# Attention block with quantised feed-forward: the first stage in another order

## The chip, the cores and the metric

The kernel runs on the eight cores of one Trainium2 chip. Each core has its own engines: TensorE (PE in the profile), VectorE (DVE), ScalarE (ACT), GpSimd (POOL), and SyncE (SP), on whose queue the transfers are issued. Every engine works through its own list of instructions in order, and waits on semaphores for the others. The metric is the device time in microseconds (us) of the slowest core.

## The reference

```python
mod = (silu(c) @ wmod).reshape(1, 6, 1, -1)          # sa, ca, ga, sb, cb, gb
h = layernorm(x) * (1 + ca) + sa                      # x: 2048 tokens x 512
k, q, v = (einsum('ihd,bpd->biph', W, h) for W in (W_K, W_Q, W_V))   # 16 heads x 128
scores = einsum('biph,biqh->biqp', k, q)              # causal mask, / sqrt(128), softmax
z = einsum('biqp,biph->biqh', softmax(scores), v)
x = x + ga * einsum('df,bqf->bqd', W_O, z_flat)
h = layernorm(x) * (1 + cb) + sb
x = x + gb * rmsnorm(ffn(h))                          # FP4 weights, silu(gate) * up
```

`ga` and `gb` are first kept away from zero. Only the first lines matter for the change: the normalised tokens `h`, their scale `1 + ca` and shift `sa`, and the queries, keys and scores of the first two heads.

## The kernel before, in words

Each core holds 256 query rows (every eighth row of x) and works on all 2048 tokens as keys. Tokens come in blocks: block 0 is the core's own 256 rows, blocks 1 to 4 are 512 tokens each. For each block VectorE takes the statistics (`block_statistics`), VectorE normalises the even tiles and ScalarE the odd ones (`normalise_even`, `normalise_odd`), TensorE transposes them into PSUM (`turn_tokens`, "the turn of block B" below), ScalarE evicts them with scale and shift as the float16 high part (`modulate_hi`), VectorE evicts them in float32 (`modulate`), and GpSimd subtracts the two to get the low part (`tokens_lo`). Every product is made of three float16 matmuls, high by high, high by low, low by high (`split_matmul`, lines 73 to 75).

The scale and shift are two 512-wide columns of silu(c) @ wmod. VectorE multiplies and sums four chunks of weights for each of four pieces (2 sections by 2 halves, one transfer each) into `wm_sum`, then TensorE sums over partitions with a matrix of ones (`first_columns`). A bound on the tokens (`bound_of_columns`, `bound_of_tokens`, `token_scales`) sets the scales of all evictions.

Heads go in eight pairs (groups 0 to 7). Each pair has a score phase (S) and a value phase (V) of 16 key tiles. In S, TensorE makes tile k's scores in one of two `ps_s` banks, ScalarE copies them to SBUF (`copy_scores`), and VectorE keeps the running maximum (`maxima`). Tiles 0 to 7 use keys of that pair (`own_keys`, job "kk"), tiles 8 to 15 multiply the tokens themselves with queries taken to token space (`key_space`, job "qp"). In V the maxima are turned and spread (jobs "turn" and "spread"), VectorE subtracts them (`shift`), ScalarE takes exponentials, GpSimd sums them; TensorE meanwhile makes the next pair's queries ("q"), keys and the rest. The tables `S_JOBS_FIRST`, `V_JOBS_FIRST` and so on say behind which tile a job stands, and `X_BANK` which of the four banks it takes: a job waits until the one before it in its bank is evicted (`spare_bank`).

The weights of each matrix (Q, K, V of a pair) are scaled by a power of two. For it ScalarE takes squares (`square`), TensorE sums them (job "norm"), VectorE makes the scale (`weight_scales`, `scales`), and GpSimd scales the weights and splits them in three instructions (`split_weight`); the slot is then free for a later load on SP's queue. TensorE transposes the keys' weights (job "kt") and ScalarE copies them (`keys_weight_copy`).

All lists are written by hand; before the loops over pairs stands the first stage, which the change is about, together with the S phase of pair 0 (`first_scores`).

## Time and profile before

| what | value |
|---|---|
| median of 2 runs | 633.32 us (632.96 to 633.68) |
| profiled execution, its own time | 634.98 us |
| its span, slowest core | 633.3 us (eight cores: 629.7 to 633.3) |
| PE busy | 545.8 us (86%) |
| DVE, ACT, POOL busy | 422.0, 347.7, 303.0 us |
| mean granted TensorE clock of the slowest core | 0.937 |

Times in rows are in us from the start of the span, on core 0 unless said. A row of the timeline gives start, duration, engine, line, operation, output <- inputs, shape and count, and in brackets how long the engine was idle before it and what ended that. PE rows overlap, since matmuls are pipelined: the step from one start to the next is what a matmul costs.

### The profile page before, as it was taken

The page shows a single profiled execution, that of the slowest core. Times are in us where ns is not written, and L with a number is a line of the kernel's source. Part 1 is how long each engine was busy: PE and PEld are TensorE (multiplying, and loading weights), DVE is VectorE, ACT ScalarE, POOL GpSimd, SP SyncE. Part 2 cuts the span into 40 slices and gives each one's busy share as a digit, 9 for nine tenths or more (in the row PEclk, how much of TensorE's full clock was granted, in tenths as well). Part 3 has the DMA queues.
Part 4 walks back from the last instruction along what each step waited for, and adds up shares of the span by engine and source line. Part 5 has one row for each costly group of instructions (what it writes and reads, how often), then busy time and mean ns, then how long its engine had stood idle before and what let it go on. Part 6 is the DMA issues. An engine that isn't in the chain of part 4 may idle for free.

```text
span 633.3 us, 13431 instructions; the slowest of 8 cores (629.7 to 633.3 us)
## 1 busy us (share of the span) xinstructions
PE 545.8 (86%) x5165; PEld 444.4 (70%) x5165; DVE 422.0 (67%) x906; ACT 347.7 (55%) x742; POOL 303.0 (48%) x307
## 2 busy tenths in 40 slices
PE   1557575698999999999999999999999897965996
PEld 1445364378779779777877988797796765963884
DVE  4667864483884697588668649876765753456885
ACT  3545765865764665575465557545551433343775
POOL 0232339473457158256725815662450345472772
PEclk9857877799999999999999999999999898878899
DMA  7930005103004002200300310110052300000000
GB/s 213 295 122 0 2 2 127 54 35 69 2 2 133 3 2 68 67 2 23 109 5 2 97 62 1 36 34 2 1 168 67 101 1 1 1 2 1 1 2 34
DMA packets 19871, 30.81 MB, mean 49 GB/s; under 512 B 4192, under 2 KB 6752, under 8 KB 19808
## 3 DMA queue, kind: packets, MB, share of 16 engines
q1 hardware_dynamic: 19808, 29.96, 16.3%
q8 instruction: 41, 0.67, 0.4%
q14 instruction: 22, 0.18, 0.1%
HBM read 29.43 MB, written 0.52 MB: 47 GB/s over the span
## 4 chain that ended last, share of the span: by engine, by line
PE 77%; DVE 9%; ACT 5%; issue 3%; POOL 3%; DMA 2%; SPq 0%; DVEq 0%; POOLq 0%; ACTq 0%
PE ps_x L73 10%; PE ps_x L75 9%; PE ps_x L74 9%; PE ps_s L73 6%; PE ps_s L74 6%; PE ps_s L75 6%; PE ps_u L73 5%; PE ps_u L75 5%; PE ps_u L74 5%; PE ps_s L873 2%; DMA w_raw<-in_w_all 2%; PE ps_u L657 2%; PE ps_u L786 1%; DVE wm_sum L1348 1%; PE ps_x L640 1%
## 5 line engine op out<-in xcount | busy, mean ns | idle before, releaser
L1887 POOL TENSOR_TENSOR acc<-acc,score 128x480 f32<-128x480 f32 (+14 forms) x120 | 94.9, 791 | 80.8 <-ACT score L1090 73.5
L1469 DVE TENSOR_TENSOR prob_lo<-score,prob_hi 128x512 f16<-128x512 f32 (+15 forms) x128 | 83.9, 656 | 20.6 <-ACT score L1090 20.6
L1074 ACT ACTIVATE score<-ps_s,q_back 128x512 f32<-128x512 f32 (+15 forms) x128 | 59.2, 486 | 50.5 <-PE ps_s L753 50.3
L1089 ACT ACTIVATE prob_hi<-score 128x512 f16<-128x512 f32 (+15 forms) x128 | 54.1, 423 | 41.5 <-DVE score L1463 22.3
L73 PE MATMUL ps_x<-wv_hi,hT_hi 128*128 128x256 f16 x256 | 69.7, 272 | 1.9 <-DVE vv_last_lo L1443 1.9
L1463 DVE TENSOR_TENSOR score<-score,ps_u 128x512 f32<-128x512 f32 (+15 forms) x128 | 53.9, 426 | 24.0 <-PE ps_u L786 24.0
L75 PE MATMUL ps_x<-wv_hi,hT_lo 128*128 128x256 f16 x256 | 69.7, 272 | 0.0
L74 PE MATMUL ps_x<-wv_lo,hT_hi 128*128 128x256 f16 x256 | 69.7, 272 | 0.0
L1454 DVE TENSOR_TENSOR ps_u<-ps_u,score 128x480 f32<-128x480 f32 (+14 forms) x105 | 45.1, 429 | 36.8 <-ACT score L1074 34.2
L1884 POOL TENSOR_SCALAR acc<-score 128x512 f32<-128x512 f32 x8 | 5.4, 675 | 120.8 <-ACT score L1090 120.8
L1090 ACT ACTIVATE score<-score 128x512 f32<-128x512 f32 (+15 forms) x128 | 53.6, 418 | 0.0
L73 PE MATMUL ps_s<-qp_hi,hT_hi 128*128 128x256 f16 (+7 forms) x256 | 49.5, 228 | 1.1 <-ACT score L1074 1.1
L74 PE MATMUL ps_s<-qp_lo,hT_hi 128*128 128x256 f16 (+7 forms) x256 | 49.1, 226 | 0.0
L75 PE MATMUL ps_s<-qp_hi,hT_lo 128*128 128x256 f16 (+7 forms) x256 | 49.0, 226 | 0.0
L73 PE MATMUL ps_u<-prob_hi,rows 128*128 128x256 f16 (+7 forms) x256 | 48.9, 229 | 0.0
L74 PE MATMUL ps_u<-prob_lo,rows 128*128 128x256 f16 (+7 forms) x256 | 48.6, 228 | 0.0
L75 PE MATMUL ps_u<-prob_hi,rows 128*128 128x256 f16 (+7 forms) x256 | 48.3, 228 | 0.0
L1062 ACT ACTIVATE vv_hi<-ps_x,v_evict 128x512 f16<-128x512 f32 x28 | 19.2, 687 | 47.9 <-PE ps_x L75 47.9
L73 PE MATMUL ps_x<-hT_hi,wt_hi 128*128 128x512 f16 x100 | 37.9, 379 | 0.7 <-DVE qp_lo L1437 0.7
L75 PE MATMUL ps_x<-hT_hi,wt_lo 128*128 128x512 f16 x100 | 37.9, 379 | 0.0
L74 PE MATMUL ps_x<-hT_lo,wt_hi 128*128 128x512 f16 x100 | 37.9, 379 | 0.0
L1443 DVE SCALAR_TENSOR_TENSOR vv_lo<-ps_x,v_evict,vv_hi 128x512 f16<-128x512 f32 x28 | 20.9, 748 | 25.0 <-ACT vv_hi L1062 25.0
(287 smaller groups left out, 1798.4 us busy)
## 6 DMA issues: line engine op xcount, KB each, us to landing
w_raw<-in_w_all SPq DMA_DIRECT2D x32, 512.0 KB, 4.0
x_in<-in_x SPq DMA_DIRECT2D x2, 1024.0 KB, 10.5
wm<-in_w_mod SPq DMA_DIRECT2D x4, 512.0 KB, 13.0
xr<-in_x SPq DMA_DIRECT2D x2, 1024.0 KB, 15.4
wm_a<-in_w_mod SPq DMA_DIRECT2D x2, 1024.0 KB, 7.9
wm_b<-in_w_mod SPq DMA_DIRECT2D x2, 1024.0 KB, 9.1
gu_words<-in_gu_packed SPq DMA_DIRECT2D x1, 704.0 KB, 6.8
x_mine<-in_x_own SPq DMA_DIRECT2D x1, 512.0 KB, 6.3
```

The costliest lines, as they stand in the source:

```text
L73: nc.tensor.matmul(dst, stat[0], mov[0], start=start, stop=False)
L74: nc.tensor.matmul(dst, stat[0], mov[1], start=False, stop=False)
L75: return nc.tensor.matmul(dst, stat[1], mov[0], start=False, stop=stop)
L1062: nc.scalar.activation(v_store(0, g)[:, 2 * part:2 * part + 2, :].rearrange("p t n -> p (t n)"), x_bank(("vv", g, part)), ACT.Copy, scale= ...
L1074: nc.scalar.activation(tile_view(score, k), s_bank(n, k), ACT.Copy, scale=q_back[:, g % 2:g % 2 + 1]).then_inc(s_copied, 1)
L1089: nc.scalar.activation(prob[0][:, at], score[:, at], ACT.Exp).then_inc(p_hi, 1)
L1090: nc.scalar.activation(score[:, at], score[:, at], ACT.Exp).then_inc(e_ready, 1)
L1443: stt(out=lo, in0=x_bank(("vv", g, part)), scalar=v_evict[:, 0:1], in1=hi, op0=ALU.mult, op1=ALU.subtract).then_inc(vv_lo, 1)
L1454: tt(here[:, :, STEP * k:], here[:, :, STEP * k:], tile_view(score, k), ALU.max).then_inc(top_step, 1)
L1463: tt(tile_view(score, k), tile_view(score, k), top_bank()[:, :, STEP * k:], ALU.subtract).then_inc(shifted, 1)
L1469: tt(prob[1][:, at], score[:, at], prob[0][:, at], ALU.subtract).then_inc(p_lo, 1)
L1887: tt(acc[:, :, STEP * k:], acc[:, :, STEP * k:], tile_view(score, k), ALU.add).then_inc(acc_step, 1)
```

## The change

- On VectorE `normalise_even(1)` stands ahead of the first `weight_scales(-2)`. The sums of the condition are made section by section: the running sum lies in PSUM (left half of bank 1) and only the last of four steps writes `wm_sum`; the second weight scale stands between the two sections.
- TensorE waits for all 16 steps before `first_columns`. The transposes of the keys' weights are taken apart: the high part before, the low part behind the columns.
- Block 1 is modulated in one piece, and "kk" 0 and 1 follow directly behind the queries, in banks 2 and 3, on TensorE. "qp" 0 and 1 move behind score tile 3, "kk" 3 behind the turn of block 3.
- The turns of blocks 2, 3, 4 stand behind score tiles 1, 3, 9 (before: ahead of tile 0, behind 3, behind 7).
- "norm" of pair 0 moves from tile 11 to tile 6, `scales(0)` on VectorE from the end of the phase to between maxima 7 and 8, and GpSimd splits Q of pair 1 ahead of the low parts of block 4 instead of behind them.

```diff
-S_JOBS_FIRST = {3: [("kk", 2), ("kk", 3)], 11: [("norm", 0)]}
+S_JOBS_FIRST = {3: [("qp", 0), ("qp", 1), ("kk", 2), ("kk", 3)], 6: [("norm", 0)]}
...
-FIRST_WEIGHTS = [("norm", -2, 0), ("norm", -1, 0), ("kt", 0, 0), ("kt", 0, 1)]
-FIRST_QUERIES = [("hb", 0, 0), ("hb", 0, 1), ("q", 0, 0), ("q", 0, 1), ("qp", 0, 0), ("qp", 0, 1), ("kk", 0, 0), ("kk", 0, 1)]
-TURN_AFTER = {3: 3, 7: 4}
+FIRST_JOBS = [("norm", -2, 0), ("norm", -1, 0), ("kt", 0, 0), ("cols", 0, 0), ("hb", 0, 0), ("kt", 0, 1), ("hb", 0, 1), ("q", 0, 0), ("q", 0, 1),
+              ("kk", 0, 0), ("kk", 0, 1)]
+FIRST_BANKS = [0, 0, 0, 1, 1, 0, 1, 0, 1, 2, 3]
+TURN_AFTER = {1: 2, 3: 3, 9: 4}
...
 def x_sequence():
...
-    seq = FIRST_WEIGHTS + [("cols", 0, 0)] + FIRST_QUERIES
+    seq = list(FIRST_JOBS)
...
 def bank_numbers():
...
-    given = {}
+    given = dict(zip(FIRST_JOBS, FIRST_BANKS))
...
-SCORES_FROM = [X_AT[("q", 0, 0)]] + [max(X_AT[j] for k in range(KT) for j in pe_jobs(i, "V", k) if j in X_AT) + 1 for i in range(G)]
+SCORES_FROM = [len(FIRST_JOBS)] + [max(X_AT[j] for k in range(KT) for j in pe_jobs(i, "V", k) if j in X_AT) + 1 for i in range(G)]
...
-            if X_BANK[n] >= 2:
+            if X_BANK[n] >= 2 and n < SCORES_FROM[0]:
+                pe.wait_ge(h_f32, DC)
+            elif X_BANK[n] >= 2:
...
-                    pe.wait_ge(wm_step, DC * (2 * s + a * 2 // DC + 1))
-                    last = nc.tensor.matmul(bank[:, s * DC + a:s * DC + a + 1], wm_sum[:, s, chunk(a)], ones[:, 0:1], start=True,
+                    pe.wait_ge(wm_step, 4 * DC)
+                    at = D // 2 + s * DC + a
+                    last = nc.tensor.matmul(bank[:, at:at + 1], wm_sum[:, s, chunk(a)], ones[:, 0:1], start=True,
...
-            if g and k < 2 and last_in_bank(g, 2 + k) is not None:
+            if k < 2 and last_in_bank(g, 2 + k) is not None:
...
         def other_jobs(i, phase, k):
...
-                do(job)
+                if job != ("kk", 0, 3):
+                    do(job)
...
-        do(FIRST_WEIGHTS[0])
+        do(FIRST_JOBS[0])
...
-        for job in FIRST_WEIGHTS[1:]:
+        do(FIRST_JOBS[1])
+        do(FIRST_JOBS[2])
+        first_columns()
+        for job in FIRST_JOBS[4:]:
...
-        first_columns()
-        for job in FIRST_QUERIES:
-            do(job)
-        for c in range(DC):
-            turn_tokens(2, c)
...
+                if (i, k) == (0, 3):
+                    do(("kk", 0, 3))
...
+        square("Q", 0)
...
-        square("Q", 0)
...
+        modulate_hi(0, 0)
+        modulate_hi(0, 1)
...
-        for n in range(DC):
-            modulate_hi(0, n)
-        modulate_hi(1, 0)
-        modulate_hi(1, 1)
+        modulate_hi(0, 2)
+        modulate_hi(0, 3)
+        for c in range(DC):
+            modulate_hi(1, c)
...
-        modulate_hi(1, 2)
...
-        modulate_hi(1, 3)
-        key_space_hi(0, 0)
-        key_space_hi(0, 1)
...
+        roots(2)
...
-        def tokens_hi(B):
-            roots(B)
-            normalise_odd(B)
+        normalise_odd(2)
...
         def first_scores():
-            tokens_hi(2)
+            copy_scores(0, 0)
+            copy_scores(0, 1)
...
-            for k in range(4):
-                copy_scores(0, k)
-            tokens_hi(3)
+            copy_scores(0, 2)
+            copy_scores(0, 3)
+            key_space_hi(0, 0)
+            key_space_hi(0, 1)
+            square("Q", 1)
+            roots(3)
+            normalise_odd(3)
...
-            own_keys_hi(0, 3)
+            square("K", 1)
...
-            for k in range(4, 8):
+            own_keys_hi(0, 3)
+            copy_scores(0, 4)
+            copy_scores(0, 5)
+            square("V", 0)
+            roots(4)
+            normalise_odd(4)
+            for k in range(6, 10):
...
-            for m, g in (("Q", 1), ("K", 1), ("V", 0)):
-                square(m, g)
-            tokens_hi(4)
...
-            for k in range(8, KT):
+            for k in range(10, KT):
...
-        def condition_times_weights():
-            for s in range(2):
-                for half in range(2):
-                    at = slice(half * D // 2, (half + 1) * D // 2)
-                    step = DC * (2 * s + half)
-                    dve.wait_ge(mod_half[s][half], 16)
-                    for c in range(DC):
-                        scalar = c_silu[:, c:c + 1]
-                        if c == 0:
-                            ts(wm_sum[:, s, at], wm[:, s, 0, at], scalar, None, ALU.mult).then_inc(wm_step, 1)
-                        else:
-                            dve.wait_ge(wm_step, step + c)
-                            stt(out=wm_sum[:, s, at], in0=wm[:, s, c, at], scalar=scalar, in1=wm_sum[:, s, at], op0=ALU.mult,
-                                op1=ALU.add).then_inc(wm_step, 1)
+        def condition_times_weights(s, half):
+            at = slice(half * D // 2, (half + 1) * D // 2)
+            step = DC * (2 * s + half)
+            here = x_bank(("cols", 0, 0))[:, 0:D // 2]
+            dve.wait_ge(mod_half[s][half], 16)
+            if step:
+                dve.wait_ge(wm_step, step)
+            ts(here, wm[:, s, 0, at], c_silu[:, 0:1], None, ALU.mult).then_inc(wm_step, 1)
+            for c in range(1, DC):
+                dve.wait_ge(wm_step, step + c)
+                stt(out=wm_sum[:, s, at] if c == DC - 1 else here, in0=wm[:, s, c, at], scalar=c_silu[:, c:c + 1], in1=here,
+                    op0=ALU.mult, op1=ALU.add).then_inc(wm_step, 1)
...
+        normalise_even(1)
...
-        normalise_even(1)
+        dve.wait_ge(silu_ready, 1)
+        condition_times_weights(0, 0)
+        condition_times_weights(0, 1)
...
-        dve.wait_ge(silu_ready, 1)
-        condition_times_weights()
+        condition_times_weights(1, 0)
+        condition_times_weights(1, 1)
...
-        bank = x_bank(("cols", 0, 0))
+        bank = x_bank(("cols", 0, 0))[:, D // 2:D // 2 + 2 * DC]
...
-        modulate(1, 0)
-        modulate(1, 1)
+        for c in range(DC):
+            modulate(1, c)
...
-        modulate(1, 2)
...
-        modulate(1, 3)
-        key_space_lo(0, 0)
-        key_space_lo(0, 1)
...
+        block_statistics(2)
+        own_keys_lo(0, 0)
+        own_keys_lo(0, 1)
+        normalise_even(2)
...
         def first_scores():
-            block_statistics(2)
-            own_keys_lo(0, 0)
-            own_keys_lo(0, 1)
-            normalise_even(2)
+            maxima(0, 0)
+            maxima(0, 1)
...
-            maxima(0, 0)
-            maxima(0, 1)
+            maxima(0, 2)
+            maxima(0, 3)
+            key_space_lo(0, 0)
+            key_space_lo(0, 1)
...
-            own_keys_lo(0, 3)
...
-            maxima(0, 2)
-            maxima(0, 3)
+            own_keys_lo(0, 3)
...
+            scales(0)
+            maxima(0, 8)
+            maxima(0, 9)
...
-            for k in range(8, KT):
+            for k in range(10, KT):
...
-            scales(0)
...
+            if B == len(BLOCKS) - 1:
+                split_weight(("Q", 1))
...
         for i in range(G + 1):
...
-                split_weight(job)
+                if job != ("Q", 1):
+                    split_weight(job)
...
```

The order of three engines at the places the prediction speaks of follows. First VectorE, from the statistics of block 1 to the columns; `ps_x<-wm,c_silu,ps_x` is a running sum in PSUM. Before:

```order
L1296 TENSOR_SCALAR vare<-mv 128x4
L1382 TENSOR_SCALAR norms<-ps_x 128x1
...
L1316 TENSOR_SCALAR xn<-x_in,mv,rstd 128x512 x2
L1382 TENSOR_SCALAR norms<-ps_x 128x1
...
L1345 TENSOR_SCALAR wm_sum<-wm,c_silu 128x256
L1348 SCALAR_TENSOR_TENSOR wm_sum<-wm,c_silu,wm_sum 128x256 x3
```

Changed:

```order
L1305 TENSOR_SCALAR vare<-mv 128x4
...
L1325 TENSOR_SCALAR xn<-x_in,mv,rstd 128x512 x2
L1389 TENSOR_SCALAR norms<-ps_x 128x1
...
L1352 TENSOR_SCALAR ps_x<-wm,c_silu 128x256
L1355 SCALAR_TENSOR_TENSOR ps_x<-wm,c_silu,ps_x 128x256 x2
L1355 SCALAR_TENSOR_TENSOR wm_sum<-wm,c_silu,ps_x 128x256
L1352 TENSOR_SCALAR ps_x<-wm,c_silu 128x256
L1355 SCALAR_TENSOR_TENSOR ps_x<-wm,c_silu,ps_x 128x256 x2
L1355 SCALAR_TENSOR_TENSOR wm_sum<-wm,c_silu,ps_x 128x256
L1389 TENSOR_SCALAR norms<-ps_x 128x1
```

The tokens no longer stand behind the first weight scale, nor the first section of the sums behind the second. Then GpSimd, at the end of the first score phase; `hT_lo` are the low parts of the tokens, four instructions a block. Before:

```order
L1876 TENSOR_TENSOR hT_lo<-h_140,hT_hi 128x512 x16
L1847 TENSOR_SCALAR w_raw<-w_raw,w_scale 128x1024
L1849 TENSOR_SCALAR wq_hi<-w_raw 128x1024
L1851 TENSOR_TENSOR wq_lo<-w_raw,wq_hi 128x1024
L1847 TENSOR_SCALAR w_raw<-w_raw,w_scale 128x1024
```

Changed:

```order
L1886 TENSOR_TENSOR hT_lo<-h_140,hT_hi 128x512 x12
L1857 TENSOR_SCALAR w_raw<-w_raw,w_scale 128x1024
L1859 TENSOR_SCALAR wq_hi<-w_raw 128x1024
L1861 TENSOR_TENSOR wq_lo<-w_raw,wq_hi 128x1024
L1886 TENSOR_TENSOR hT_lo<-h_140,hT_hi 128x512 x4
L1857 TENSOR_SCALAR w_raw<-w_raw,w_scale 128x1024
```

The last block's low parts now stand behind the split of Q. Last ScalarE, from the end of block 3 to that of block 4, changed list only (before, all three squares and the turned block 4 stood between the copies of tiles 7 and 8):

```order
L1054 ACTIVATE kk_hi<-ps_x,k_evict 128x512
L1079 ACTIVATE score<-ps_s,q_back 128x384
L1079 ACTIVATE score<-ps_s,q_back 128x352
L1025 ACTIVATE square_junk,squares<-w_raw 128x1024
L984 ACTIVATE std<-vare 128x4
L993 ACTIVATE xn<-xr,nmr,rstd 128x512 x2
L1079 ACTIVATE score<-ps_s,q_back 128x320
L1079 ACTIVATE score<-ps_s,q_back 128x288
L1079 ACTIVATE score<-ps_s,q_back 128x256
L1079 ACTIVATE score<-ps_s,q_back 128x224
L1007 ACTIVATE hT_hi<-ps_u,cols 128x512 x4
```

The copies of tiles 6 to 9 now stand between the normalised block 4 and its eviction.

## Rows read from the trace of the kernel before

**Rows 1.** The page: its head, and TensorE and its clock in 40 slices.
```profile
span 633.3 us, 13431 instructions; the slowest of 8 cores (629.7 to 633.3 us)
PE   1557575698999999999999999999999897965996
...
PEclk9857877799999999999999999999999898878899
```
**Rows 2.** Windows: length, busy time by engine, PEclk, DMA share, GB/s.
```profile
180.00:300.00 120.00, 118.27 (x1256) 97.93 (x1253) 86.58 (x179) 71.00 (x163) 65.33 (x63) 1.00 0.12 37
```
**Rows 3.** Timeline of PE, then DVE, where pair 0 goes from S to V.
```profile
92.96 0.63 PE L777 MATMUL ps_s<-ident,top 128*128 128x128 f32 x4 [0.44 <-DVE top L1454]
98.51 0.37 PE L73 MATMUL ps_s<-hq_hi,wq_hi 128*128 128x256 f16 x1 [4.93 <-POOL wq_lo L1851]
...
103.43 0.69 DVE L1463 TENSOR_TENSOR score<-score,ps_u 128x512 f32<-128x512 f32 x1 [8.29 <-PE ps_u L786]
```
**Rows 4.** Timeline of POOL there.
```profile
84.07 4.69 POOL L1876 TENSOR_TENSOR hT_lo<-h,hT_hi 128x512 f16<-128x512 f32 x4 [7.72 <-DVE h L1327]
93.90 1.14 POOL L1847 TENSOR_SCALAR w_raw<-w_raw,w_scale 128x1024 f32<-128x1024 f32 x1 [5.13 <-issue]
...
96.25 2.12 POOL L1851 TENSOR_TENSOR wq_lo<-w_raw,wq_hi 128x1024 f16<-128x1024 f32 x1
```
**Rows 5.** Timeline of DVE, first stage up to the columns.
```profile
22.40 0.16 DVE L1382 TENSOR_SCALAR norms<-ps_x 128x1 f32<-128x1 f32 x1 [4.68 <-PE ps_x L673]
...
25.47 3.26 DVE L1348 SCALAR_TENSOR_TENSOR wm_sum<-wm,c_silu,wm_sum 128x256 f32<-128x256 f32 x3
...
30.86 1.52 DVE L1348 SCALAR_TENSOR_TENSOR wm_sum<-wm,c_silu,wm_sum 128x256 f32<-128x256 f32 x3
33.49 0.16 DVE L1633 COPY cols<-ps_x 128x4 f32<-128x4 f32 x1 [1.11 <-PE ps_x L630]
```
**Rows 6.** Timeline of ACT, then PE, first stage.
```profile
16.84 1.52 ACT L988 ACTIVATE xn<-x_in,nmr,rstd 128x512 f32<-128x512 f32 x2 [1.82 <-DVE nmr L1310]
...
26.41 1.02 ACT L1037 ACTIVATE wt_lo<-ps_x 128x1024 f16<-128x1024 f16 x1
...
32.44 1.02 PE L630 MATMUL ps_x<-ones,wm_sum 128*128 128x1 f32 x4 [0.81 <-DVE wm_sum L1348]
...
39.39 0.37 PE L73 MATMUL ps_x<-hq_hi,wq_hi 128*128 128x256 f16 x1 [3.08 <-POOL hq_lo L1876]
...
56.21 3.64 PE L657 MATMUL ps_u<-ident,xn 128*128 128x128 f32 x16 [3.45 <-DVE xn L1316]
...
68.64 1.91 PE L657 MATMUL ps_u<-ident,xn 128*128 128x128 f32 x16
81.24 3.65 PE L657 MATMUL ps_u<-ident,xn 128*128 128x128 f32 x16 [7.50 <-DVE xn L1316]
```
**Rows 7.** Timeline of DVE, S phase of pair 0 and behind it.
```profile
46.61 1.57 DVE L1437 SCALAR_TENSOR_TENSOR qp_lo<-ps_x,k_evict,qp_hi 128x512 f16<-128x512 f32 x2
...
61.43 2.46 DVE L1289 BATCH_NORM_STATS2 stats<-xr 128x6 f32<-128x512 f32 x4
...
64.29 0.42 DVE L1451 COPY top<-score 128x512 f32<-128x512 f32 x1
64.81 0.66 DVE L1454 TENSOR_TENSOR top<-top,score 128x480 f32<-128x480 f32 x1
...
73.12 2.22 DVE L1454 TENSOR_TENSOR top<-top,score 128x448 f32<-128x448 f32 x2
...
136.62 0.67 DVE L1454 TENSOR_TENSOR ps_u<-ps_u,score 128x480 f32<-128x480 f32 x1
```
**Rows 8.** The chain of waits: one matmul of 512 columns each.
```profile
47.80 0.21 PE ps_x L74
...
115.94 0.43 PE ps_s L74
```
**Rows 9.** Transfers by line: count, KB each, us to landing.
```profile
wm<-in_w_mod SPq DMA_DIRECT2D x4, 512.0 KB, 13.0
```

## The prediction

> **What bounds the kernel now.** I read the page first: the span is 633.3 us, and TensorE is busy nine tenths in nearly every slice from the eleventh to the thirty-third, but only one to eight tenths in the ten before [rows 1]. A window of the steady part has it busy 118.3 of 120 us at full clock [rows 2]. The change touches nothing behind pair 0, and every later transfer and job hangs on work of the stage before it, so a shift at the start of pair 0's value phase should arrive at the end in full. I take as its mark VectorE's first subtraction of the maxima, at 103.43 [rows 3]. What can be won lies ahead of it.
>
> Two waits there matter. VectorE stands 4.68 us for the second weight sum before it begins the sums of the condition, and the columns are ready only at 33.49 [rows 5]. And TensorE, having turned the maxima at 92.96, waits 4.93 us for the low part of Q of pair 1 [rows 3]: GpSimd splits it from 93.90 to 98.37, since its scale comes behind all maxima on VectorE [rows 4]. The spread of the maxima stands behind those queries on TensorE, so the whole value phase waits. The profiled execution took 634.98 us with a span of 633.3, the median of the two runs is 633.32; I work the change out against the span and take the difference from the median, as the 1.7 us around the span should stay.
>
> **The head, up to the queries.** ScalarE's part of block 1 waited 1.82 us for VectorE, which stood behind the first weight scale [rows 6]. With the block ahead of the scale it goes 1.4 us earlier, and so the turn of block 1 and the second weight sum: about 21.0 for 22.40 [rows 5]. The first section of the sums now fills the time until then. Its pieces must have landed; the four transfers took 13.0 us in the middle [rows 9] and were issued between 4.4 and 8.1, so the last lands at about 21, and it is read at about 24. A piece costs 1.87 us (0.35 and 1.52, [rows 5]). The third piece then starts at 21.0 + 0.85 = 21.85 and the fourth ends at 25.7, with 0.1 for each piece as below.
>
> One of twelve steps is 1.75 us too long before (3.26 for three, where three others take 1.52 [rows 5]), while GpSimd's subtraction runs. An output and an input in PSUM go with only one operand in SBUF; the eviction from PSUM with GpSimd busy beside it kept 0.79 for 512 columns (1.57 for two [rows 7]), while two operands from SBUF took 2.22 for two maxima [rows 7]. So I expect this stall to go. What PSUM itself costs: a maximum of 480 columns took 0.67 with PSUM as input and output and 0.66 with both in SBUF [rows 7]; so nothing for the twelve steps. The four first multiplies have one input and one output; no row shows that form with 256 columns into PSUM. I take 0.1 for each: at least 0, at most 0.35, a doubling. This term is 0.4 us, at most 1.4.
>
> The Trainium skill (VectorE: DVE Perf Modes, the TRN2 errata) gives VectorE a fixed 120 cycles for a PSUM source against 58 for SBUF, at 0.96 GHz; as an estimate by it the twelve steps would cost 65 ns more each, 0.8 us in all, and the time would be 629.3 instead of the forecast below. The pair of maxima speaks against that.
>
> TensorE now waits for all sixteen steps and then makes eight column sums in a row: two times 1.02 [rows 6] instead of once, 1.0 us more. The columns are then at 27.8 for 33.49: 5.7 us earlier. But the copy of the transposed weights' low part (1.02 us [rows 6], before done well ahead) now stands in ScalarE's list between the second and third eviction of block 0, behind a transpose that waits for the bound on TensorE. It costs 1.2 us on the path. The queries start 4.5 us earlier, at 34.9 for 39.39 [rows 6].
>
> **From the queries to block 2.** The token-space queries ran from 44.5 to 47.4 between queries and keys; they leave this place, so keys of pair 0 end 2.9 us earlier still. The turn of block 2 comes at 48.8 for 56.21 [rows 6]: 7.4 us earlier. Block 1 in one piece costs nothing: its low parts take 4.69 us on GpSimd, as block 4's [rows 4], follow block 0's last at 34.9 and are done at 39.6, and the queries end at 40.0. If they weren't, TensorE would wait for that difference.
>
> **From block 2 to block 4 it is given back.** Evicting block 2 takes 5.2 us from its turn (56.21 to 61.43, [rows 6, 7]). Then, in VectorE's new list: statistics of block 3 (2.9, from 61.43 to the next work at 64.29), two maxima (1.2, by the 0.66 of one), the first low part of the token-space queries (0.79) [rows 7]. "kk" 2 needs the bank of those queries, so only here can it start, 10.1 us after the turn, TensorE having idled over 5 us. Before, such an idle left the clock low: the turns behind 3.45 and 7.50 us of idleness took 3.64 and 3.65, the one inside work 1.91 [rows 6]; a matmul of 512 columns 0.43 for 0.21 [rows 8]. So its twelve take 5.1 us, and the turn of block 3 comes 15.2 us after that of block 2 instead of 12.4: only 4.6 us ahead of before.
>
> From there: turn (1.9), "kk" 3 (12 at 0.216: 2.6), its eviction behind block 3's on ScalarE (1.8), statistics (2.9), two maxima (1.15), normalising on both engines and a copy (2.5), then score tiles 8 and 9 ahead of the turn of block 4 (2.6 and 2.2 at the low clock), with 0.15 of small waits: 17.8 us where 12.6 stood (68.64 to 81.24 [rows 6]). So the turn of block 4 starts at 81.8, 0.6 us later than before, though two tiles are then done.
>
> GpSimd: the scale of Q is ready at about 79.1 (maxima 6 and 7 wait for ScalarE's copies), the split takes 4.47 [rows 4], to 83.6; the low parts of block 4 can start at 83.8 (1.9 behind the turn) and take 4.69, to 88.5 for 88.76. That is the wait that ends last: tile 12 needs them. So the phase ends 0 to 0.9 us earlier, I take 0.5. The load of K of pair 2 on SP's queue waits for the split of Q and goes 14 us earlier, ahead of its use; the value weights' also.
>
> **The passage to the value phase.** The queries of pair 1 no longer wait: 4.9 us less [rows 3]. GpSimd's split of K and V now begins at 88.5, beside the last maxima, which take both operands from SBUF. They can be held by up to one instruction (2.12 [rows 4]); at least nothing. Two maxima in such company took 2.22 [rows 7] for 1.2, so I take 0.6, and nothing in the value phase.
>
> **Sum:** 0.5 + 4.9 - 0.6 = 4.8 us. The mark goes to 98.6, the time to 633.3 - 4.8 = **628.5 us**.
>
> **Rivals.**
> 1. Early gain kept (0.25). TensorE's clock stays high across the short waits: "kk" 2 takes 2.6 for 5.1, tiles 8 and 9 take 2.4 less, the scale comes 2.5 us sooner, and the queries take half of their 2.6. The phase ends 2.5 sooner, the queries 1.3: 624.7 us. For it: TensorE works over 10 us in one piece before. Against: each row behind over 3 us of idleness is low.
> 2. The last maxima and the split collide in full, and the first value phase, where ScalarE works 24 of 29 us and GpSimd's order is tighter, takes some back (0.17). With 2.1 for 0.6 and 1 us of the latter: 631.0 us. For it: GpSimd is the engine that ends last.
> 3. The other side, slower (0.04): the split stands ahead of block 4's low parts, so any delay of the scale now delays the scores as well. The place is GpSimd's list between blocks 3 and 4; the price is 1 us for each us that the scale comes behind 79.1, and from 83.9 on it is slower than before. A low clock all through the stage would do it: "kk" 0, 1 and 3 cost 2.6 more each and the turn of block 3 0.5, 8.3 in all, which gives 636.8. Against: the clock rose in the same queries at 44.5 before and was high at 47.80 [rows 8].
> 4. The order of PSUM sums doesn't remove the stall (0.04): GpSimd's two subtractions hold VectorE for 1.75 each. The head goes 3.5 later, the phase's end about 2: 630.5 us.
>
> The forecast has the remaining 0.5, with 626.5 to 630.
>
> **Numbers.** The range takes in rivals 1, 2 and 4 with their bounds: 623.8 to 632.0. 2% of 633.3 is 12.7 us, about what a measurement of this kernel can tell from no change. To win that, the mark would have to lie at 90.7, before block 4's low parts are done; only an error of mine in the whole middle gives it: 0.03. Slower by 2% means 646, beyond even rival 3: 0.01. Within 2%: 0.96.
>
> **What will show it.** The column sums end near 27.8, with no long step among the twelve. Queries near 34.9; turns of blocks 2, 3, 4 near 48.8, 64 and 81.8; "kk" 2 idle before it over 4 us, released by VectorE's `qp_lo`. GpSimd goes without a gap from the split of Q into block 4's low parts, ending near 88.5. No wait for `wq_lo` behind the turned maxima, the mark at 98.6, and the same 4.8 us at the start of pair 1 and at the end. It is wrong if the mark moves and the span doesn't, if the clock in the windows from 50 to 93 is far from that of before, or if the split doesn't stand beside the maxima.

## The result: no gain, and the profile after

The new kernel took 635.56 us (median of all 38 runs) beside 635.09 for the kernel before (all 37 runs) on the same chips. Runs in which a die worked at a lower clock are left out of every ratio and of every time below; a4_turn4_at7, and the kernel before in the first set of experiments, had no others and so have no time to compare, and the rows of a2, a3 and a4 come from such executions. The ratio of new to before is 1.0022, 95% interval 1.0016 to 1.0028. So the new kernel is about 1.4 us slower, where 628.5 with a range to 632.0 was forecast. The profiled run of after took 635.54.

The page of after, its head, TensorE and the clock in 40 slices [rows 1 of before]:
```profile
span 633.8 us, 13435 instructions; the slowest of 8 cores (629.5 to 633.8 us)
...
PE   1575677699999999999999999999999889965996
...
PEclk9768876799999999999999999999999888878899
```
The steady part is as it was. The stage in front has moved, as the timeline of its slowest core (5) shows. First VectorE (start, duration, what, and in brackets the idle time before it and what ended that), with one row of GpSimd between, then TensorE:
```profile
16.14 0.15 DVE L1389 TENSOR_SCALAR norms<-ps_x 128x1 f32<-128x1 f32 x1
...
17.51 1.01 DVE L1355 SCALAR_TENSOR_TENSOR ps_x<-wm,c_silu,ps_x 128x256 f32<-128x256 f32 x2
...
19.14 0.49 DVE L1352 TENSOR_SCALAR ps_x<-wm,c_silu 128x256 f32<-128x256 f32 x1
19.67 1.01 DVE L1355 SCALAR_TENSOR_TENSOR ps_x<-wm,c_silu,ps_x 128x256 f32<-128x256 f32 x2
20.12 2.12 POOL L1861 TENSOR_TENSOR wk_lo<-w_raw,wk_hi 128x1024 f16<-128x1024 f32 x1 [18.58 <-ACT wk_hi L1036]
...
20.72 0.48 DVE L1355 SCALAR_TENSOR_TENSOR wm_sum<-wm,c_silu,ps_x 128x256 f32<-128x256 f32 x1
...
26.22 3.58 PE L634 MATMUL ps_x<-ones,wm_sum 128*128 128x1 f32 x16 [3.23 <-DVE wm_sum L1355]
29.83 0.16 DVE L1643 COPY cols<-ps_x 128x4 f32<-128x4 f32 x1 [3.67 <-PE ps_x L634]
```
```profile
36.55 0.37 PE L73 MATMUL ps_x<-hq_hi,wq_hi 128*128 128x256 f16 x1 [3.90 <-POOL hq_lo L1886]
...
50.39 1.94 PE L661 MATMUL ps_u<-ident,xn 128*128 128x128 f32 x16 [0.72 <-DVE xn L1325]
59.90 0.61 PE L73 MATMUL ps_x<-hT_hi,wt_hi 128*128 128x512 f16 x1 [5.06 <-DVE qp_lo L1444]
64.99 2.15 PE L661 MATMUL ps_u<-ident,xn 128*128 128x128 f32 x16
```
No step of the sums is long any more, though a GpSimd subtraction runs beside them (the 3.26 of [rows 5] is gone). The columns came 3.7 us sooner than before, the queries 2.8, the turn of block 2 5.8, that of block 3 3.7 [rows 5, 6]. That is the slowest core against the slowest. On the mean of the eight cores it is 3.0 us for the columns (32.65 to 29.68), 2.2 for the queries, 4.9 for block 2 and 1.4 for block 3, and the turn of block 4 comes 3.3 us later (78.60 to 81.90).

The passage to the value phase, GpSimd and then VectorE of the same core:
```profile
85.47 4.68 POOL L1886 TENSOR_TENSOR hT_lo<-h,hT_hi 128x512 f16<-128x512 f32 x4 [1.05 <-DVE h L1336]
90.14 1.11 POOL L1857 TENSOR_SCALAR w_raw<-w_raw,w_scale 128x1024 f32<-128x1024 f32 x1
91.34 1.04 POOL L1859 TENSOR_SCALAR wk_hi<-w_raw 128x1024 f16<-128x1024 f32 x1
92.46 2.13 POOL L1861 TENSOR_TENSOR wk_lo<-w_raw,wk_hi 128x1024 f16<-128x1024 f32 x1
94.58 1.12 POOL L1857 TENSOR_SCALAR w_raw<-w_raw,w_scale 128x1024 f32<-128x1024 f32 x1
95.78 1.04 POOL L1859 TENSOR_SCALAR wv_hi<-w_raw 128x1024 f16<-128x1024 f32 x1
```
```profile
92.20 0.32 DVE L1461 TENSOR_TENSOR top<-top,score 128x128 f32<-128x128 f32 x1 [3.06 <-ACT score L1079]
93.16 3.69 DVE L1461 TENSOR_TENSOR top<-top,score 128x96 f32<-128x96 f32 x3 [0.64 <-ACT score L1079]
98.12 0.69 DVE L1465 TENSOR_REDUCE most<-ps_s 128x4 f32<-128x512 f32 x1 [1.27 <-PE ps_s L781]
103.27 0.69 DVE L1470 TENSOR_TENSOR score<-score,ps_u 128x512 f32<-128x512 f32 x1 [4.46 <-PE ps_u L790]
```
Three maxima, of 96, 64 and 32 columns, end 3.69 us after the first of them starts. Three GpSimd instructions end in that stretch, at 94.59, 95.70 and 96.82, and the last maximum ends at 96.85: as if each maximum waited for one of them. The 4.93 us wait for the low part of Q [rows 3] is gone, but the mark stands at 103.27 for 103.43.

The mark (the first subtraction of the maxima) has to be read on all cores. Mean of the eight, in us: `low` is the end of block 4's low parts on GpSimd, `most` the start of the reduction behind the last maximum, `mark` as said, `next` the same one pair later.

| | low | most | mark | next |
|---|---|---|---|---|
| before | 86.0 | 92.2 | 101.3 | 160.0 |
| after | 89.7 | 97.7 | 102.1 | 160.7 |

So against the average core the change made the score phase 3.7 us longer and the maxima 1.8 more, and what it took from the way from `most` to the mark (9.1 to 4.4) doesn't quite pay for that.

### The profile page after: what moved, and what is told of

Read it like the earlier page. It is cut to its first block, busy times and chain, and to the rows that moved or that the text cites. A ratio compares the mean times of both kernels' runs of the same rounds, so it can differ in the third digit from the quotient of the medians.

```text
span 633.8 us, 13435 instructions; the slowest of 8 cores (629.5 to 633.8 us)
## 1 busy us (share of the span) xinstructions
PE 551.0 (87%) x5165; PEld 446.2 (70%) x5165; DVE 423.8 (67%) x906; ACT 346.0 (55%) x742; POOL 302.1 (48%) x307
## 3 DMA queue, kind: packets, MB, share of 16 engines
HBM read 29.43 MB, written 0.52 MB: 47 GB/s over the span
## 4 chain that ended last, share of the span: by engine, by line
PE 76%; DVE 10%; ACT 5%; POOL 3%; issue 3%; DMA 2%; SPq 0%; DVEq 0%; POOLq 0%; ACTq 0%
PE ps_x L73 10%; PE ps_x L74 9%; PE ps_x L75 9%; PE ps_s L73 6%; PE ps_s L74 6%; PE ps_s L75 6%; PE ps_u L73 5%; PE ps_u L75 5%; PE ps_u L74 5%; PE ps_s L877 2%; DMA x_in<-in_x 2%; PE ps_u L790 1%; DVE stats L1298 1%; DVE h L1336 1%; PE ps_x L644 1%
## 5 line engine op out<-in xcount | busy, mean ns | idle before, releaser
L1476 DVE TENSOR_TENSOR prob_lo<-score,prob_hi 128x512 f16<-128x512 f32 (+15 forms) x128 | 82.6, 646 | 22.0 <-ACT score L1095 21.9
L73 PE MATMUL ps_s<-qp_hi,hT_hi 128*128 128x256 f16 (+7 forms) x256 | 51.4, 234 | 7.9 <-POOL hT_lo L1886 4.0
L74 PE MATMUL ps_s<-qp_lo,hT_hi 128*128 128x256 f16 (+7 forms) x256 | 51.2, 233 | 0.0
L75 PE MATMUL ps_s<-qp_hi,hT_lo 128*128 128x256 f16 (+7 forms) x256 | 51.1, 234 | 0.0
L73 PE MATMUL ps_x<-hT_hi,wt_hi 128*128 128x512 f16 x92 | 35.9, 390 | 5.1 <-DVE qp_lo L1444 5.1
L73 PEld LDWEIGHTS ps_s<-qp_hi,hT_hi 128*128 128x128 f16 x256 | 25.6, 103 | 15.5 <-issue 8.5
L75 PE MATMUL ps_x<-hT_hi,wt_lo 128*128 128x512 f16 x92 | 35.9, 390 | 0.0
```

Of the source, the lines that this page charges most:

```text
L73: nc.tensor.matmul(dst, stat[0], mov[0], start=start, stop=False)
L74: nc.tensor.matmul(dst, stat[0], mov[1], start=False, stop=False)
L75: return nc.tensor.matmul(dst, stat[1], mov[0], start=False, stop=stop)
L1476: tt(prob[1][:, at], score[:, at], prob[0][:, at], ALU.subtract).then_inc(p_lo, 1)
```

## The experiments

Twelve experiments ran in three sets: ten variants, one of them twice, and the new kernel once more. The first set (a1 to a4) was on one chip; the second and third on another, where the kernel before took 649.6 and 648.8 us (medians), with a granted clock of 0.93 from 200 to 600 us on core 0 (b1_split_beside) where before in the shown execution and a1_hold_k had 0.96 and 0.97. So times are compared inside a set only, or as ratios to the runs of before of that set. In the first set neither the kernel before nor the new one can serve, and a2_sbuf_cols stands in for the new kernel: its mark (102.0) and time (635.87) are those of after.

| | low | most | mark | next | time |
|---|---|---|---|---|---|
| a2_sbuf_cols | 89.4 | 97.4 | 102.0 | 160.7 | 635.87 |
| a3_q_behind | 88.7 | 96.7 | 100.5 | 158.2 | 632.63 |
| a1_hold_k | 89.3 | 94.6 | 97.4 | 156.5 | 631.45 |
| a4_turn4_at7 | 88.0 | 95.9 | 100.1 | | |
| b1_split_beside | 85.9 | 93.5 | 102.9 | 164.9 | ratio 1.0048 (1.0032 to 1.0064) |
| after_again | 89.4 | 97.4 | 101.9 | 162.8 | 1.0018 (0.9995 to 1.0042) |
| c1_all | 90.2 | 95.6 | 98.4 | 160.9 | 1.0009 (0.9994 to 1.0025) |
| a1b_hold_k | 89.5 | 94.7 | 97.5 | 159.4 | 0.9979 (0.9959 to 1.0000) |
| d1_keys_first | 90.7 | 95.9 | 98.6 | 160.2 | 0.9977 (0.9954 to 1.0000) |
| e1_low_first2 | 85.5 | 91.9 | 96.0 | 156.2 | 0.9937 (0.9913 to 0.9962) |
| c2_low_first | 86.8 | 93.3 | 97.0 | 155.9 | 0.9933 (0.9911 to 0.9954) |
| e2_scale_early | 87.7 | 91.5 | 94.2 | 153.8 | 0.9882 (0.9862 to 0.9901) |

**a1_hold_k: nothing of GpSimd beside the last maxima.**
```
+                if job == ("K", 1):
+                    pool.wait_ge(top_step, KT)
```


> The changed kernel, but GpSimd splits K and V of pair 1 only once all sixteen maxima of pair 0 are taken. Theory A (GpSimd's three K instructions hold the last maxima, whose operands both lie in SBUF: 3.69 us for the last three where 0.8 stood before): the last three maxima take under 1.0 us, the first subtraction of the maxima comes 2.5 to 3 us sooner on every core, and the span falls by as much, to a ratio of about 0.997 to 0.998 against the kernel before. Theory B (the last maxima are late because TensorE runs its last four tiles at the low clock and ScalarE's copies come late): the three still take over 2.5 us or start later, and the time stays within 1 us of the changed kernel, ratio 1.001 to 1.003.

Its five runs took 630.80 to 632.32, those of a2_sbuf_cols 635.47 to 636.40: 4.4 us less between the medians. VectorE and GpSimd of core 5:
```profile
93.18 0.26 DVE L1461 TENSOR_TENSOR top<-top,score 128x96 f32<-128x96 f32 x1 [0.67 <-ACT score L1079]
93.82 0.52 DVE L1461 TENSOR_TENSOR top<-top,score 128x64 f32<-128x64 f32 x2 [0.38 <-ACT score L1079]
94.44 1.12 POOL L1857 TENSOR_SCALAR w_raw<-w_raw,w_scale 128x1024 f32<-128x1024 f32 x1 [4.27 <-DVE top L1461]
95.61 0.69 DVE L1465 TENSOR_REDUCE most<-ps_s 128x4 f32<-128x512 f32 x1 [1.27 <-PE ps_s L781]
98.72 0.69 DVE L1470 TENSOR_TENSOR score<-score,ps_u 128x512 f32<-128x512 f32 x1 [2.42 <-PE ps_u L790]
```
GpSimd idles 4.27 us and starts K's split 4.3 us later, and the kernel gets faster. The last maximum ends at 94.34 instead of 96.85, 2.5 us sooner; from `most` to the mark it is 3.11 instead of 5.15, 2.0 more (1.6 on the mean of the cores). The second part is TensorE's clock. In both kernels it was 0.50 of full on this core ahead of the queries. In after TensorE then stood 2.38 us for the held maxima and went on at 0.57, as the windows of core 5 show (length, busy time by engine, granted clock, DMA share, GB/s):
```profile
90.00:97.00 7.00, 4.32 (x60) 4.11 (x61) 3.80 (x4) 4.19 (x9) 6.67 (x7) 0.50 0.05 6
97.00:104.00 7.00, 7.00 (x48) 6.11 (x48) 1.42 (x3) 1.16 (x4) 2.03 (x1) 0.57 1.05 238
```
Its queries took 0.42 us a matmul there. In a1_hold_k TensorE had no such wait, and the clock rose in the middle of the queries; the same core:
```profile
95.00:96.00 1.00, 1.00 (x6) 0.76 (x5) 0.39 (x1) 0.98 (x3) 0.92 (x2) 0.50 0.00 0
97.00:98.00 1.00, 1.00 (x15) 0.98 (x14) 0.00 (x0) 1.00 (x3) 1.00 (x1) 1.00 0.00 0
```
Most of its queries took 0.27. Theory A held for the maxima (0.78 us for the forecast under 1.0); the mark came 4.7 us sooner than in after on the mean, more than the 2.5 to 3 it gave. Of that 1.6 lie between `most` and the mark, by the clock, which the theory had left out, and 0.5 ahead of the low parts' end.

**b1_split_beside: the same collision put into the kernel before.**
```
+        nc.gpsimd.tensor_scalar(junk[1], flat, 1.0, 1.0, ALU.mult, ALU.mult).then_inc(junk_step, 1)
+        nc.gpsimd.tensor_scalar(junk[0], flat, 1.0, None, ALU.mult).then_inc(junk_step, 1)
...
+        tt(junk[1], flat, junk[0], ALU.subtract).then_inc(junk_step, 1)
```


> The kernel before, with three extra GpSimd instructions of 128x1024 (two scalings and one subtraction, of the forms of a weight's split, 1.1 + 1.04 + 2.13 us; their results are overwritten later) behind the low parts of block 4, so beside the last four maxima. The order of the new kernel is not touched. Theory A (a run of GpSimd instructions holds a maximum with two operands in SBUF for about one instruction each time): the last maxima end 1.5 to 3 us later than 92.8 of before, the scales and the split of Q with them, and the mark (first subtraction of the maxima) moves from a mean of 101.3 to 103 to 104; the time is 1.5 to 3 us above that of before. Rival (in the new kernel the maxima were late for another reason, the queries beside them or the clock): the last maxima keep their 0.26 and 2 x 0.26, mark and time stay within 0.5.

The second of the three instructions has one factor where that of a split has two, and took 2.9 us and not 1.04, so the extra work was 6.2 us and not 4.3. Core 0, VectorE and GpSimd:
```profile
88.33 0.26 DVE L1455 TENSOR_TENSOR top<-top,score 128x96 f32<-128x96 f32 x1 [0.22 <-ACT score L1075]
88.86 2.12 POOL L1919 TENSOR_TENSOR wv_lo<-w_raw,wv_hi 128x1024 f16<-128x1024 f32 x1
89.07 2.29 DVE L1455 TENSOR_TENSOR top<-top,score 128x64 f32<-128x64 f32 x2 [0.49 <-ACT score L1075]
```
The two smallest maxima took 2.29 beside the subtraction, for 0.52 in the kernel before. On the other seven cores the same two maxima had begun before the subtraction and kept their 0.52, and what was held is the second instruction of the weight scale behind them, as on core 1:
```profile
89.96 0.52 DVE L1455 TENSOR_TENSOR top<-top,score 128x64 f32<-128x64 f32 x2 [0.49 <-ACT score L1075]
90.36 2.12 POOL L1919 TENSOR_TENSOR wv_lo<-w_raw,wv_hi 128x1024 f16<-128x1024 f32 x1
90.60 1.91 DVE L1385 TENSOR_SCALAR norm_half<-norms 128x3 int32<-128x3 int32 x1
```
It took 1.91 us for 0.17, until the subtraction ended, and it has three columns and only one input in SBUF. So on every core VectorE lost 1.7 to 1.8 us to the subtraction, and the split of Q came 1.4 us later on the mean. That a GpSimd instruction holds VectorE, without the new order, is shown; that it must be a maximum, or an instruction of two inputs, is not. The kernel before became 3.1 us slower (1.0048 of 649.6), as theory A had it (1.5 to 3). The mark is at 102.9, 1.6 later than on the chip of before; where the other 1.5 us arise no run shows. The run also has before's order on another chip, with `low` at 85.9 as the mean of before.

**a2_sbuf_cols: sums in SBUF, columns one by one as before.**
```
-                    pe.wait_ge(wm_step, 4 * DC)
+                    pe.wait_ge(wm_step, DC * (2 * s + a * 2 // DC + 1))
...
-            here = x_bank(("cols", 0, 0))[:, 0:D // 2]
+            here = wm_sum[:, s, at]
```


> The changed kernel, but the sums of the condition run in SBUF as before and TensorE makes the column sums as each piece lands. Theory A (the wait for all sixteen steps costs more than the stall that PSUM avoids: eight column sums took 3.58 us in one go): one step of the last piece is stalled by up to 1.8 us beside GpSimd's subtraction, and the columns are still ready 0.5 to 1.2 us sooner than 29.83; the queries start as much sooner. Theory B (PSUM is worth it): the columns come later than in the changed kernel by 1 us or more. In both the total moves by less than 1.5 us, ratio 1.000 to 1.003.

Core 5:
```profile
15.18 0.15 DVE L1389 TENSOR_SCALAR norms<-ps_x 128x1 f32<-128x1 f32 x1
...
24.86 3.45 DVE L1355 SCALAR_TENSOR_TENSOR wm_sum<-wm,c_silu,wm_sum 128x256 f32<-128x256 f32 x3
24.88 2.12 POOL L1861 TENSOR_TENSOR wq_lo<-w_raw,wq_hi 128x1024 f16<-128x1024 f32 x1 [3.47 <-ACT wq_hi L1036]
...
29.43 0.16 DVE L1643 COPY cols<-ps_x 128x4 f32<-128x4 f32 x1 [1.11 <-PE ps_x L634]
```
Two runs of three steps are long again (3.26 and 3.45, beside the splits of K and Q), so PSUM does take the stalls away, 3.7 us of them. Against that, the four first multiplies cost 0.14 each less here, and only the last two columns stand behind the last piece, 1.02 for 3.58: 3.1 us. So 0.6 us should be left in favour of PSUM, and the rows have it if both kernels are read from the same point, the first weight scale's `norms`: from there to the columns it is 14.2 to 14.4 us on the eight cores here, and 13.7 on all eight in after. That the columns of this core stand at 29.43 for 29.83 comes from the start of the stage, where this execution was 1.0 us ahead (15.18 for 16.14); on the mean of the cores it is 29.65 for 29.68. Neither theory held: of the 3.7 us the wait for all sixteen steps and the dearer multiplies give back 3.1. PSUM sums with the columns made piece by piece, which might keep both gains, didn't run.

**a3_q_behind: Q's split behind block 4's low parts**, its call moved from ahead of them to the head of the jobs of that phase.

> The changed kernel, but GpSimd splits Q of pair 1 behind the low parts of block 4 again (the scale stays early). Theory A (GpSimd's list is the bound at the end of the score phase): block 4's low parts start with the evictions and end about 1 us sooner than 90.14, tile 12 with them, but Q's split (4.5 us) now stands beside the last maxima, and TensorE waits for it under 1.5 us instead of 4.93; the first subtraction within 1 us of the changed kernel. Theory B (TensorE and ScalarE bound the phase there): low parts sooner but tile 12 not.

It took 632.06, 632.63 and 633.29, 3.2 us less than a2_sbuf_cols. The low parts end 1.0 us sooner than in after, as theory A had it, but the mark comes 1.7 sooner, more than its 1. Core 6 has the last maxima held just as in after (`91.40 3.69`), and the queries no longer wait: Q's split ends at 92.8, ahead of `most` at 96.4. The low parts start 2.4 us behind the turn of block 4, for 3.0 in after: there the maximum of 224 columns took 1.56 for 0.39 here, held by Q's subtraction, and VectorE's first `h` stood behind it, 1.4 behind ScalarE's first eviction for 0.8 here. That is the same collision at a second place.

**a4_turn4_at7: block 4 turned behind tile 7**, with ScalarE's and VectorE's evictions in step (`TURN_AFTER = {1: 2, 3: 3, 7: 4}`).

> The changed kernel, but block 4 is turned behind tile 7 as before, with its evictions ahead of tiles 8 and 9. Theory A (GpSimd's list bounds the end: scale, split of Q, low parts): the turn of block 4 starts 4 to 5 us sooner, near 77.5, GpSimd's low parts start right behind the split, under 1 us sooner than before, and the time moves by at most 1 us, ratio 1.000 to 1.003. Theory B (the late turn is what costs): the phase ends 3 us sooner or more and the ratio is about 0.997.

It has no time to compare; its rows up to the mark are read. On cores 2 and 3 the turn stands at 76.6 and 75.8, but the split of Q still begins at 79.1 and 78.3 and the low parts start only when it ends, at 83.5 and 82.7. The last maxima took 3.7 again. So the turn, 5.9 us sooner on the mean, brought the low parts' end only 1.7 us forward and the mark 2.0 (theory A gave the low parts under 1). In after the low parts waited for the evictions of the turned block, 1.05 us behind the split; here they wait for the split of Q, and so for its scale.

**d1_keys_first: the 5 us idle before "kk" 2 taken out**, K held.
```
-S_JOBS_FIRST = {3: [("qp", 0), ("qp", 1), ("kk", 2), ("kk", 3)], 6: [("norm", 0)]}
+S_JOBS_FIRST = {3: [("kk", 2), ("qp", 0), ("qp", 1), ("kk", 3)], 6: [("norm", 0)]}
```


> The new kernel with K's split held as in a1_hold_k, and in the first score phase the keys piece 2 ahead of the token-space queries on TensorE, ScalarE and VectorE, so that it need not wait for their bank. Theory A (the 5.06 us before it are idle and the phase behind hangs on them): TensorE goes on behind the turn of block 2, keys piece 2 starts near 52 for 59.9, the turn of block 3 comes 2 to 3 us sooner than 65.0; block 4's turn follows by 1 to 2, but the split of Q and the low parts stand on GpSimd, so mark and time gain 1 to 2 us on a1_hold_k (97.4, 631.65). Rival (the idle only moves to the place before the queries or score tile 4, as VectorE with statistics and maxima sets the pace): the turn of block 3 stays at 64 to 65 and the time within 0.5 us of a1_hold_k.

The rival held in the main. Core 0, TensorE:
```profile
49.14 1.94 PE L661 MATMUL ps_u<-ident,xn 128*128 128x128 f32 x16 [0.72 <-DVE xn L1325]
63.54 3.60 PE L661 MATMUL ps_u<-ident,xn 128*128 128x128 f32 x16 [3.92 <-DVE xn L1325]
```
From turn to turn it is 14.4 us, for 14.2 to 14.6 in after; the idle time now stands before the turn of block 3, which waits for VectorE's normalising, and the turn itself runs at the low clock. The time is within noise of a1b_hold_k, but the split of Q begins at 80.6 on the mean for 79.0 there, and the mark comes at 98.6 for 97.5: the keys first cost 1 us at the mark. An idle of TensorE in which VectorE is the engine behind is no lever.

**c1_all** (a1's hold, a2's sums, d1's keys, a4's turn) and **c2_low_first** (the same with Q's split behind the low parts).

> A combination: K's split held, condition sums in SBUF with the columns piece by piece, keys piece 2 first, and block 4 turned behind tile 7. Theory A (from here the wait that ends last is the chain turn of block 4, split of Q, low parts on GpSimd): each gives 0.4, 1 to 2 and about 3 us sooner low parts; the mark goes from 97.4 of a1_hold_k to 92.5 to 95 and the time to 626 to 629.5 us. Rival (the value phase of pair 0 or the loads of the next weights take it back): the mark goes as said but the time stays at 630 to 632.

> c1_all with the split of Q of pair 1 behind block 4's low parts instead of ahead. Theory A: the low parts end 3 to 4 us sooner than in c1_all, tiles 12 to 15 as well, but then the split of Q (4.3 us) runs beside the last maxima and holds them as K's did in the new kernel; mark and time within 1 us of c1_all, with the last maxima at 2 to 3.7 us instead of 0.8. Rival (two waits each of one instruction are the most it can cost): mark 1.5 to 3 us ahead of c1_all.

c1_all missed its forecast: mark 98.4 for 92.5 to 95, and no gain in time. The split of Q began at 79.31 on core 0, as in a1_hold_k, and the low parts where it ended, so the earlier turn was hidden; on the mean it began at 80.7, late by the keys first as in d1_keys_first. Nor could the sums in SBUF give the 0.4 us they were taken for (a2_sbuf_cols: they cost 0.6). c2_low_first came out ahead, though its last eight maxima stand in one run of 8.12 us, in which those beside GpSimd were held (core 0):
```profile
83.45 8.12 DVE L1461 TENSOR_TENSOR top<-top,score 128x256 f32<-128x256 f32 x8
```
The low parts ended 3.4 us sooner, and that was worth more than the hold. The mark is 1.4 us ahead of c1_all, where theory A had it within 1 and the rival 1.5 to 3 ahead; by the ratios the time is 4.9 us less, so most of the gain arises behind the mark, and no run shows why.

**e1_low_first2** (c2 with the keys back in their place), **e2_scale_early**, **a1b_hold_k**, **after_again**.

> c2_low_first with the keys piece 2 put back behind the token-space queries, as the new kernel has it: condition sums in SBUF, block 4 turned behind tile 7, split of Q behind block 4's low parts, split of K held until the last maximum. Theory A (in d1_keys_first the idle only moved, VectorE sets the pace of the middle): mark and time within 0.7 us of what c2_low_first gave against before (ratio 0.9933). Rival (the order of the keys was worth something): 1 to 2.5 us slower than that, ratio 0.995 to 0.997.

The ratio is that of c2_low_first (0.9937 for 0.9933), as theory A said; the mark came 1.0 us sooner, where it had 0.7 at most. That is again the 1 us of the keys at the mark.

> The split of Q ahead of the low parts, K's held, condition sums in SBUF, block 4 turned behind tile 7, and the weight norms and scales of pair 1 taken ahead of maxima 6 and 7 instead of behind. Theory A (the chain scale, split of Q, low parts, last maxima ends last): the split of Q starts 1 to 1.8 us sooner than 79.7 of a1_hold_k, the low parts end near 87, nothing runs beside the last maxima, and the mark is at 94.5 to 96.5 for 97.4 in a1_hold_k; ratio to before 0.991 to 0.994. Rival (ScalarE's square of V and its copies set that time, or the value phase takes it back): mark 97 to 98, ratio as a1_hold_k here within 0.001.

The edit of e2, beside the hold, sums in SBUF and turn behind tile 7, is the norms' job in slot 5 for 6, and
```
+            scales(0)
             maxima(0, 6)
             maxima(0, 7)
-            scales(0)
```
Core 0 of e2_scale_early, GpSimd and then VectorE:
```profile
78.21 1.14 POOL L1855 TENSOR_SCALAR w_raw<-w_raw,w_scale 128x1024 f32<-128x1024 f32 x1 [4.46 <-issue]
...
82.84 4.83 POOL L1884 TENSOR_TENSOR hT_lo<-h,hT_hi 128x512 f16<-128x512 f32 x4
```
```profile
89.61 0.26 DVE L1461 TENSOR_TENSOR top<-top,score 128x96 f32<-128x96 f32 x1 [0.22 <-ACT score L1079]
...
94.19 0.69 DVE L1470 TENSOR_TENSOR score<-score,ps_u 128x512 f32<-128x512 f32 x1 [2.01 <-PE ps_u L790]
```
The low parts end at 87.7, no maximum behind them is held, and TensorE's queries run at the high clock (2.7 us from `most` to the mark). Theory A's order of events held, and it went further than its forecast: mark 94.2 for 94.5 to 96.5, ratio 0.9882 for 0.991 to 0.994. It beats both kernels, by 1.2% the one before.

The split of Q begins at 78.2 on the mean, 0.6 us sooner than in a1_hold_k, though the stage ahead of it was later in this execution: from the turn of block 3 it is 12.6 us for 14.7. The low parts, their block turned earlier, start where the split ends; that is 1.6 us of the 3.2 that the mark gains on a1_hold_k. Another 1.5 lie between the low parts' end and `most` (3.8 us for 5.3). There the clock of core 0 was 1.00 from 84 us on, where that of a1b_hold_k, with TensorE busy only 0.53 of the 4 us from 84 to 88, was 0.50 from 88 to 94. c1_all differs from this kernel only in the order of the keys, worth about 1 us, and in the place of the scale, and its mark is 4.2 later; so as an estimate the scale is worth 3 us.

> a1_hold_k once more, for a ratio beside the same runs of before: the new kernel with K's split held until the last maximum. Theory A: 3.5 to 4.5 us less than the new kernel, 2 to 3 less than before, ratio 0.995 to 0.997. Rival (the chip of its first run was special): ratio within 0.002 of 1.

> The new kernel unchanged, as the fixed point of this set: ratio to before 1.001 to 1.003, as in its first runs (1.0022). If it comes out under 1.000 or over 1.005 here, ratios of variants from different chips can't be set beside each other to better than that.

after_again held: it repeats the first ratio. a1b_hold_k missed: it is faster than before by 1.4 us, where 2 to 3 was forecast, with an interval that reaches 1, and faster than after_again by about 2.5, where 3.5 to 4.5 was forecast and the first set gave 4.4 against a2_sbuf_cols. Its mark is as early as there (97.5), but from the mark to the next it is 61.9 us for 59.1: part of the gain is lost in pair 0's value phase, where the clock from 120 to 150 us was 0.86 to 0.95 (cores 0 and 5) for 1.00 in the first set. Why the clock was lower there isn't shown.

## Why the prediction was wrong

The direction failed: 4.8 us of gain forecast, 1.4 us of loss measured. By its own steps:

- **Sums in PSUM.** Right: no stall, 1.01 for two steps and 0.48 for the third; the 0.1 for a first multiply was 0.14. The Trainium skill (VectorE: DVE Perf Modes, the TRN2 errata) would have had each step 65 ns longer, as an estimate by its fixed costs. The rows don't show it: a step took 1.01 / 2 = 0.505 with the running sum in PSUM and 1.52 / 3 = 0.507 in SBUF. The 0.14 of the multiply is another thing, as its source lies in SBUF and only its output in PSUM.
- **The column sums: the first term that failed.** I took the row of 1.02 with x4 [rows 6] for four columns, and added one such row. It is two columns: a matmul in f32 stands as two records (the eight sums are x16, 3.58 us). The term was 2.6 us and not 1.0, and the columns came at 29.8 for 27.8; the other 0.4 is the end of the sums, at 26.2 for 25.7. Counted together with the multiplies it leaves the sums in PSUM a gain of 0.6 us (a2_sbuf_cols).
- **Low copy of the weights, queries, turns.** Queries 36.55 for 34.9, turn of block 2 50.39 for 48.8: late by what the columns were, less 0.4, as the low copy cost 0.8 (queries 6.7 behind the columns for 5.9 before) and not 1.2. "kk" 2 waited 5.06 and was released by `qp_lo`, as said; turn of block 3 64.99 for 64.0, of block 4 82.43 for 81.8; Q's split began at 79.66 for 79.1. Right, and "given back" was right. But d1_keys_first shows that the wait for the bank is not its cause, as the turn of block 3 then waits for VectorE's normalising. And the rule it was priced by, a low clock behind each wait of over 3 us, was a reading of core 0 alone: on cores 1, 4, 5 and 7 of before the turn of block 2 took 1.94 us behind a wait of 3.44. For "kk" 2 it did hold on core 5 of after (0.43 us a matmul from start to start).
- **Low parts of block 4.** Start 85.47 for 83.8: 0.6 from the turn, and 3.0 behind it for my 1.9. Of that, 0.6 is the maximum that Q's subtraction held (a3_q_behind); the rest was my estimate, which is 2.4 also with nothing beside. I had put the split on GpSimd's list and costed nothing of it on VectorE. Phase's end 90.15 for 88.5.
- **The last maxima beside K's split: the second term that failed, and the largest.** 0.6, with 2.12 as upper bound, was taken; 2.5 to 2.9 was measured on VectorE (a1_hold_k, 3.69 for 0.78), and 2.0 more on core 5, where TensorE's clock stayed low behind the wait. The bound was wrong in kind: it allowed one instruction of GpSimd for the whole group, while three maxima were held by three of them, one after the other. The row used for 0.6, two maxima in 2.22, had GpSimd's instructions of 128x512 beside it (four in 5.23 us on that core), half the size of those of a split. Rival 2 had the mechanism, with 2.1 for it and a chance of 0.17; it had neither the clock nor the second place. Rival 3 had the direction, slower than before, but by a late scale of Q; the split of Q began 0.6 us late at most, so that isn't what happened.
- **The wait for the low part of Q.** Right: gone, 4.7 us from `most` to the mark on the mean.
- **The measure: the third term that failed.** All sums were made against core 0 of before, the slowest. Its turns of blocks 3 and 4 stood at 68.64 and 81.24 [rows 6]; core 1 of the same execution had
```profile
55.16 1.94 PE L657 MATMUL ps_u<-ident,xn 128*128 128x128 f32 x16 [3.44 <-DVE xn L1316]
65.60 1.91 PE L657 MATMUL ps_u<-ident,xn 128*128 128x128 f32 x16
78.33 3.65 PE L657 MATMUL ps_u<-ident,xn 128*128 128x128 f32 x16 [7.57 <-DVE xn L1316]
```
  From turn 2 to turn 3 core 0 took 12.4 us and the other seven 10.4 to 11.4: from 55 to 60 us its clock was 0.50, that of core 1 was 1.00. So its mark of 103.43 was 2.1 above the mean, and its low parts' end 2.7. A middle stage that on core 0 was to end where it did before ended 3.7 us later than on the mean core. Against the mean mark of 101.3 my 98.6 would have been a gain of 2.7, before the failed terms: 3.5 us of them (98.6 forecast, 102.1 measured) turn it into the loss of 0.8 at the mark.
- **Steady part untouched, shift arrives in full.** The mean moved 0.8 at the mark, 0.7 a pair later, and the time 1.4. Over the first set it holds roughly too: a1_hold_k is 4.5 ahead of a2_sbuf_cols at the mark, 4.2 a pair later and 4.4 at the end, though a3_q_behind goes from 1.5 to 2.5 to 3.2.

What stays open: how much of the low clock on single cores is chance, and why the gains and losses at the mark change on the way through pair 0's value phase, by 2 to 3 us in a1b_hold_k and 3.7 between c1_all and c2_low_first. Both causes of the loss in the last maxima, the hold and the clock, were removed together in a1_hold_k, so their shares are read from its rows and not from a run of each.

## What to carry to other kernels

Work moved on GpSimd can be a cost on VectorE: before a split is put earlier, list which VectorE instructions will now stand beside it with all their operands in SBUF, even small ones of one input, and count for each group the whole run of GpSimd's instructions, not one. Take the baseline of a stage from all cores and not from the slowest, whose delay may be its own, and set two executions beside each other from a common point and not from the start of the span. And shorten the wait that ends last (here the scale of Q) rather than the idle time of an engine that waits for another.

## What the runs showed of the hardware

- Maxima of 96, 64 and 32 columns with both inputs in SBUF took 3.69 us beside GpSimd's instructions of 128x1024 and 0.78 without. The sums with one input in PSUM weren't held by the same subtraction (1.01 for two), while three steps in SBUF took 3.26 and 3.45 beside it for 1.52. In b1_split_beside an instruction of one input in SBUF and three columns took 1.91 us for 0.17. The Trainium skill (GPSIMD Engine Reference, Key points) names two kinds of VectorE instruction that contend with GpSimd, those with two inputs in SBUF and those in a two-port performance mode. The maxima and the sums agree with the first kind; of which mode the held instruction of one input ran in no run tells. VectorE was the side held in these rows: GpSimd's subtraction kept its 2.12 to 2.13.
- On core 5 a granted clock of 0.50 ahead of a wait of 2.4 us on TensorE, between the last scores and the turn of the maxima, was followed by 0.57 behind it, and the queries there took 2.0 us more. Without the wait (a1_hold_k) the clock rose from 0.50 to 1.00 in the middle of the same queries.
- Eight f32 column sums of one column each took 3.58 us at the low clock (core 5 of after, granted clock 0.50), 0.45 each.
